# A fused recurrence, attention and mixture-of-experts kernel: gates ahead of value products, one filling product at the front, the last two tiles in banks of their own

### Which function is being tuned?

```python
u = einsum(x, W_in) + b_in                       # three projections: real, imaginary, skip
h = scan(h * lam + gamma * (u0 + i u1))          # complex linear recurrence along the positions
out = h.real @ M0 - h.imag @ M1 + u2 + biases
y = layernorm(gelu(out @ w1 + b1) @ w2 + b2 + out) * g + b
z = layernorm(x + y)
q, k, v = layernorm1(z) @ Wqkv                   # 16 heads of 8, 4 key/value heads
att = causal_softmax(q k / sqrt(8)) v            # attends over the 8 sequences, per position
h2 = z + att @ Wproj
l2 = layernorm2(h2)
gate = softmax(l2 @ Wrouter)                     # 8 experts, the two best kept
moe = sum_e gate_e * (gelu(l2 @ W1_e) @ W2_e)    # every expert computed for every token
result = layernorm(z + h2 + moe)
```

### What does the change do?

Six edits:

1. TensorE's front has one filling product of 512 columns instead of three.
2. In `exp_steps` the two steps that build the power of two stand in front of two polynomial steps, inside their links, and are no links of their own.
3. `top_logit(0)` leaves the biased logits in PSUM, where the logits are.
4. VectorE's `gate(0)` comes ahead of `values_products(1)`.
5. `expert_biases` has a clock-keeping product behind each of its 1-column products; of the separate ones, 5 behind the first set and 3 ahead of the second go, and 5 ahead of the second norm's transposes become 4.
6. The second half's last pair of tiles is split: tile 6 goes to bank[1][0] and tile 7 to bank[1][1], and each has a signal, a statistics chain, a root, a normalisation and a store of its own.

The diff, cut:

```diff
-        def pair_of(q, pair):
-            return slice(HALF * q + 2 * pair, HALF * q + 2 * pair + 2)
+        parts = [slice(0, 2), slice(2, 4), slice(4, 6), slice(6, 7), slice(7, 8)]
+        parts_of = [(0, 1), (2, 3, 4)]
...
         def moe_bank(q, e, n):
-            return bank[q][0 if e == NE - 1 and n % HALF >= 2 else 2 + e % 2]
+            if e == NE - 1 and n % HALF >= 2:
+                return bank[q][1 if n == NS - 1 else 0]
+            return bank[q][2 + e % 2]
...
-            for n in range(0, NS, 2):
-                sp.wait_ge(y_done, n // 2 + 1)
-                sp.dma_start(out_d[:, n:n + 2, :], res[:, n:n + 2, :]).then_inc(stored, 16)
-            sp.wait_ge(stored, 16 * NS // 2)
+            for k, t in enumerate(parts):
+                sp.wait_ge(y_done, k + 1)
+                sp.dma_start(out_d[:, t, :], res[:, t, :]).then_inc(stored, 16)
+            sp.wait_ge(stored, 16 * len(parts))
...
+                def horner(m):
+                    if m == 4:
+                        v.tensor_scalar(turns, turns, 127.0, 8388608.0, ALU.add, ALU.mult)
+                    if m == 3:
+                        v.tensor_copy(bits, turns)
+                    return v.scalar_tensor_tensor(series, series, 1.0 / math.factorial(m), arg, ALU.add, ALU.mult)
+
                 for m in range(6, 0, -1):
-                    yield lambda m=m: v.scalar_tensor_tensor(series, series, 1.0 / math.factorial(m), arg, ALU.add, ALU.mult)
-                yield lambda: v.tensor_scalar(turns, turns, 127.0, 8388608.0, ALU.add, ALU.mult)
-                yield lambda: v.tensor_copy(bits, turns)
+                    yield lambda m=m: horner(m)
...
-                logits, biased = logits_bank(q).rearrange("p (s e) -> p s e", e=NE), rt[:, 0, t]
+                logits = logits_bank(q).rearrange("p (s e) -> p s e", e=NE)
+                biased = logits if q == 0 else rt[:, 0, t]
...
             top_logit(0)
+            gate(0)
             values_products(1)
-            gate(0)
...
                 for m in range(NE * part, NE * part + NE):
                     t.matmul(bank[0][1][:, m:m + 1], ew1[:, m // NF, m % NF * P:m % NF * P + P], vec("l2b"), start=True, stop=True)
+                    keep_warm(bank[part][0], 1)
...
-                    if n % HALF == HALF - 1 or e == NE - 1 and n % HALF == 1:
+                    if n % HALF == HALF - 1 or e == NE - 1 and (n % HALF == 1 or n == NS - 2):
...
-            for n in range(3):
-                t.matmul(bank[0][0], win[:, 0, :], xT[:, 1, :], start=True, stop=True)
+            t.matmul(bank[0][0], win[:, 0, :], xT[:, 1, :], start=True, stop=True)
...
             expert_biases(0)
-            keep_warm(bank[0][0], 5)
...
             project_att(0)
-            keep_warm(bank[1][0], 3)
             expert_biases(1)
             preload_x1(1)
-            keep_warm(bank[1][0], 5)
+            keep_warm(bank[1][0], 4)
```

37 lines of the change are left out of this document (18 added, 19 removed).

### Where does the old version spend its time?

How to read it: one execution, slowest core, us unless ns; L and a number is a source line. 1 busy time by engine, 2 the same in 40 slices (tenths; PEclk the granted TensorE clock), 3 DMA queues, 4 the chain that set the end, 5 groups by cost and what they waited for, 6 DMA issues and landing times. The chain is left out here.

```text
span 145.9 us, 2036 instructions; the slowest of 8 cores (143.3 to 145.9 us)
## 1 busy us (share of the span) xinstructions
PE 124.5 (85%) x643; PEld 89.7 (61%) x643; DVE 104.7 (72%) x355; ACT 64.7 (44%) x141; POOL 51.3 (35%) x57
## 2 busy tenths in 40 slices
PE   0199999999999979593989999599999999999920
PEld 0133554444443728382777788499788999999920
DVE  2899999069989996997999999940367884003493
ACT  4013222650002328567654755576682467763300
POOL 6000006930000024464996079742550045430011
PEclk9999999999999999999999999999999999999995
DMA  4999999500000000000000000000000002000002
GB/s 57 251 294 330 343 321 337 202 0 4 0 0 0 0 0 2 0 0 0 4 2 0 0 0 0 0 4 0 0 2 7 0 0 72 0 4 0 0 0 72
DMA packets 4042, 8.43 MB, mean 58 GB/s; under 512 B 448, under 2 KB 1472, under 8 KB 3776
## 3 DMA queue, kind: packets, MB, share of 16 engines
q1 hardware_dynamic: 4032, 8.31, 18.4%
HBM read 7.78 MB, written 0.52 MB: 57 GB/s over the span
## 5 line engine op out<-in xcount | busy, mean ns | idle before, releaser
L1159 PEld LDWEIGHTS rest<-ew,xprev 128*128 128x128 f32 x240 | 28.8, 192 | 3.5 <-issue 2.6
L1159 PE MATMUL rest<-ew,xprev 128*128 128x128 f32 x240 | 29.3, 275 | 1.9 <-ACT post L910 1.9
L1016 PE MATMUL sums<-xprev,tableT 128*128 128x512 f32 x56 | 25.1, 594 | 0.0
L919 ACT ACTIVATE xprev<-sums,hidden_bias 128x512 f32<-128x512 f32 x30 | 19.9, 702 | 6.8 <-PE sums L1141 6.8
L709 DVE SCALAR_TENSOR_TENSOR z<-rest,gates,z 128x128 f32<-128x128 f32 x28 | 8.0, 344 | 17.1 <-PE rest L1159 13.8
L312 POOL TENSOR_TENSOR rs<-var_eps,minus_half 128x4 f32<-128x4 f32 x8 | 8.5, 1064 | 29.5 <-DVE var_eps L558 29.5
L1016 PEld LDWEIGHTS sums<-xprev,tableT 128*128 128x128 f32 x56 | 10.2, 190 | 10.6 <-issue 10.5
L340 POOL TENSOR_TENSOR z<-z,post 128x512 f32<-128x512 f32 x8 | 10.2, 1272 | 11.9 <-ACT post L910 11.9
L1139 PE MATMUL sums<-l_high,ew_low 128*128 128x512 f32 x30 | 13.1, 436 | 0.3 <-ACT xprev L919 0.3
L998 PE MATMUL rest<-xT,win 128*128 128x512 f32 x8 | 6.6, 1000 | 6.9 <-DMA xT<-xT_dram 6.9
L910 ACT ACTIVATE post<-rest,gates 128x128 f32<-128x128 f32 x32 | 9.2, 378 | 6.4 <-PE rest L1159 3.7
(11 more groups left out here) (207 smaller groups left out, 241.7 us busy)
## 6 DMA issues: line engine op xcount, KB each, us to landing
xprev<-xprev_dram SPq DMA_DIRECT2D x14, 256.0 KB, 8.5
ew<-ew_dram SPq DMA_DIRECT2D x2, 1024.0 KB, 14.5
xT<-xT_dram SPq DMA_DIRECT2D x2, 256.0 KB, 5.3
x_in<-x_dram SPq DMA_DIRECT2D x1, 512.0 KB, 9.3
out<-z SPq DMA_DIRECT2D x4, 128.0 KB, 1.8
mixw<-mixw_dram SPq DMA_DIRECT2D x1, 384.0 KB, 8.7
win<-win_dram SPq DMA_DIRECT2D x1, 192.0 KB, 7.4
attw<-attw_dram SPq DMA_DIRECT2D x1, 164.0 KB, 10.9
```

What stands on the lines that cost most here:

```text
L919: a.activation(hT[:, q, e % 2, f, :], h_bank(q, e, f), ACT.Gelu_apprx_tanh, bias=hidden_bias[:, m:m + 1]).then_inc(hT_done, 1)
L1016: last = t.matmul(bank[q][part], tableT[:, j, part, :], xprev[:, q, j, :], start=(j == 0), stop=(j == NCH - 1))
L1159: last = t.matmul(moe_bank(q, e, n)[:, cols(n)], hT[:, q, e % 2, f, cols(n)], ew2[:, e, f, :], start=(f == 0), stop=(f == NF - 1))
```

### What were the times without the change?

| what | us |
|---|---|
| median of the 3 timed runs | 152.98 |
| lowest and highest of them | 148.2, 153.2 |
| the profiled execution | 147.72 |
| its span, slowest core (core 3) | 145.9 |
| its span, shortest core (core 1) | 143.3 |
| busy on core 3: TensorE, VectorE, ScalarE, GpSimd | 124.5, 104.7, 64.7, 51.3 |

### Did it help?

Change in run time: -2.5%.

| what | before | after |
|---|---|---|
| median of the timed runs (4 each) | 150.59 (148.09 to 153.2) | 144.55 (144.03 to 144.81) |
| ratio, after to before | | 0.9753, 95% interval 0.9707 to 0.9799 |
| the profiled execution | 147.72 | 144.55 |
| its slowest core | core 3, 145.9 | core 3, 142.6 |

A forecast was written before the change was run, and what follows sets the result against it. TensorE's way through its experts, then an 8 us serial tail, bound core 3. Its terms, -1.72 - 2.2 + 0.3 + 0 = -3.6, gave 142.3; slowest core 142.3 to 142.7, with 1.8 us, 144.2 us; range 143.0 to 147.4.

The forecast's parts named there:

- The front, -1.72: TensorE's front: two filling products, four records of 0.43 us, go; 1.72 us gained on core 3, 0.5 on cores 2 and 4.
- rival (b): TensorE drops to 1.2 GHz right behind the input products for seven records; 3.0 us lost, 147.2 us; chance 0.12.
- The gates, -2.2: First half's expert stage: earlier shift and gates start expert 2's output products at 91.85 instead of 94.02; 2.2 us gained.
- gain 0.51: Shift of the top logit, unhindered with its PSUM operand, lets expert 2's input products start at 87.15; 0.51 us gained.
- Rival (c): PSUM operands are held like the others, gates 1.3 us late; 0.51 us lost, 144.7 us; chance 0.05.
- the worse case: VectorE's 1024-element value product waits for GpSimd's third product until 90.8, ends at 92.0; covered by 0.9 us.
- Clock-keeping, +0.3: Clock-keeping products ahead of the second norm's transposes: 1.0 us more, 0.7 of it hidden; 0.3 us lost.
- Where it no longer falls, 1.1 (core 2), 1.0 (core 5) and 0.5 us (core 4) come back: First transposes to the second norm's: clock-keeping products hold the clock and return these times; 0 in core 3's sum.
- rival (a): The clock falls on the core that is slowest otherwise; 1.0 us lost, 145.2 us; chance 0.16.
- The tail, 0: Last two tiles handled singly: 3.03 us against 3.04, store landing unchanged; 0, bounds -0.9 and +0.4 us.
- the sign named for being wrong, over 0.4: The prediction is wrong if the tail from the last output product grows by over 0.4 us.
- 0.17 a column, so 0.55 for one: GpSimd's root in the tail: 1.06 us for four columns, 0.72 for two, so 0.55 for a single tile.

### Why was the prediction right in its sum and wrong in some of its steps?

**The front, -1.72.** Right for core 3: -1.71, with 0.36 of later input against it. Right that cores with an early input gain only what the table gains, and that this is 0.5. One reading behind it was wrong: core 2 did not stand idle for the table before the change, its table transposes follow the fillings at 13.78 without a gap; only core 4 waited. The rival (b), the clock dropping behind the input products, happened once, in the run with the operand put back, on core 7, whose filling ended earliest of all (9.83). Its timeline, where the table's transposes start:

```profile
12.74 0.30 PE L1014 MATMUL sums<-ident,table 128*128 128x128 f32 x1 [1.89 <-issue]
```

And its windows behind that:

```profile
14.00:16.00 2.00, 2.00 (x5) 0.81 (x4) 1.89 (x5) 0.38 (x1) 0.00 (x0) 0.60 1.00 360
16.00:18.00 2.00, 2.00 (x5) 0.99 (x4) 1.87 (x9) 0.38 (x1) 0.00 (x0) 0.55 1.02 329
```

After 1.89 us of idling the clock is 0.60 and 0.55, and the transposes of the attention input come at 58.44 instead of 56.76: 1.7 us, where 3.0 was forecast. It hits a core with an early input, so it doesn't set the time. The argument against (b), that a core idled 1.00 us and kept its clock, did not reach that far. Core 3 of the run with the store from ScalarE idled 1.64 us there and kept 1.00 from 12 to 18 us.

**The gates, -2.2.** The sum was right, -2.32, and every row foretold is there. The step that failed is the operand's share, "gain 0.51", with the other 1.7 of the 2.2 left to the order, as if the two added. The operand alone brings 1.9 of 2.1 and the order alone 1.8; the second adds the rest. The prediction counted only the earlier input products of expert 2, and not that an earlier value product is held for the rest of GpSimd's first product instead of the whole second one. Rival (c) did not come; it was priced at 0.51, and the operand back in SBUF costs 0.4. Of the value product the worse case came, with 3.12 us, and was covered as said: the sums behind it end near 93.9, TensorE wanted them at 95.21. Cores 1 and 6 gained 0.5, as said, and the run with both edits undone shows why they had been ahead: a product that slipped in.

**Clock-keeping, +0.3.** +0.20 where the clock holds. The forecast of a granted clock of 1.00 from 60 to 80 us on every core was wrong: four of eight fell. The step that failed is "Where it no longer falls, 1.1 (core 2), 1.0 (core 5) and 0.5 us (core 4) come back". The products were added on both sides of the 1.25 us gap, and not in it. This is rival (a)'s event, but on cores that had about that much to spare: core 2 came to 142.3 and core 4 to 142.4, beside core 3, 142.6, which did not fall. That the forecast of the time held is owed to this, and it is luck, since nothing in the forecast kept the slowest core from falling. In two of the other three timed runs the slowest core has the granted clock of a fallen one (0.973 and 0.984), at 144.81 and 144.55 us.

**The tail, 0.** It grew by 0.44 on core 3 and by 0.3 in the mean over the cores. Counted from the last output product to the end it is 6.64 us on core 3 for 6.21, so the sign named for being wrong, over 0.4, came. The step that failed is "0.17 a column, so 0.55 for one": the root of tile 7 took 0.72 (tile 6's took the 0.55). The rest is the end behind it, +0.1 in the mean; on core 3 it was +0.23, within the scatter of one core to the next (2.30 to 2.65 in that run).

**What was not in the sum.** The root in front of the second attention input: 7.10 to 6.67 on core 3, a gain of 0.43. On every core read here the stretch is 7.1 exactly where this root takes 1.42 or 1.43 us; what lengthens it is open, and no core had it in the runs with the front, the exponential, the rows of clock-keeping products or both gate edits put back, so none of these edits alone is what shortened it. And the later input, +0.36. These two nearly cancel. The tail's +0.44 and 0.1 in rests remain, less 0.2 from gates and clock-keeping: -3.6 was forecast for the span, -3.36 came.

### What carries over to other kernels?

Two edits that both shorten one late chain don't add up: find the point from which the consumer waits, here gates some 10 us behind the second norm's transposes, and ask which edit alone crosses it. Products that keep TensorE's clock belong into the wait itself; one by one beside it they cost 0.2 us and still left falls on some four cores in ten. And with eight cores whose inputs land 3 us apart, read an edit worth 0.5 us from its own stretch on every core, since the whole time mixes it with whose input came last.

### What did the runs show of the chip that was not expected?

- The same gap of 1.25 us let the clock fall on 27 of 64 cores; with four products in it 1 of 16 fell, and with three filling products 50 us earlier none of eight (by the granted clocks of the timed runs 106 of 248, 1 of 40, 2 of 24).
- A VectorE instruction with both inputs in SBUF beside GpSimd takes a handful of values, not any: the same 1024-element product took 1.21, 1.83, 2.43, 2.99 and 3.12 us, by which of GpSimd's three products it met; a 128x32 subtraction took 1.52, and 0.20 with one input in PSUM.
- A root over one column took 0.55 us for tile 6 and 0.72 for tile 7, on every core.
- A 64 KB store ended as long behind the last normalisation as one of 128 KB, 2.2 to 2.4 us in the mean, from SyncE and from ScalarE.
